# Another PSUM bank for the output sums of the state space, in a one-core ViT block

### What is the reference?

```
xz = x @ W_in + b_in;  xc, z = split(xz)
xc = silu(causal_conv(xc) + conv_b)                    # 4 taps, per channel
delta = softplus(xc @ W_dt + b_dt)[..., :8]
Bm, Cm = split((xc @ W_x + b_x)[..., 16:])             # input and output terms, 8 wide each
decay = exp(-delta);  xn = xc[..., :8]
h = h * decay_t[:, None, :] + B_t[:, None, :] * x_t[:, :, None]     # scan over 16 tokens
y_t = einsum('bj,bij->bi', C_t, h)
out = pad(y) * silu(z) @ W_out + b_out                 # and h + out is the residual
```

### Which lines change?

The output sums (C) go to bank 5 and the input sums stay in bank 3, each with a start flag and a semaphore of its own (`c_acc`, `b_acc`). VectorE waits for `b_acc` ahead of the first product and for `c_acc` only ahead of the second, which now signals `cz_ready`. The residuals of the four tiles use banks 6, 7, 0, 5 instead of 5, 6, 7, 0, and the last one, in bank 5, waits for `cz_ready`. TensorE's wait for `sz_ready` moves from behind the residuals to ahead of them.

```diff
--- before.py
+++ after.py
@@ -104,7 +104,7 @@
 
 
 T_BANK = (((4, 5), (2, 3)), ((1, 2), (7, 0)), ((1, 2), (5, 6)))
-H2_BANK = (5, 6, 7, 0)
+H2_BANK = (6, 7, 0, 5)
 PT_BANK = (5, 6, 6, 5)
 O_BANK = ((7, 0, 3, 4), (1, 2, 5, 6))
 X1_BANK = (7, 0, 3, 4)
@@ -298,7 +298,8 @@
             sem(n) for n in ("scattered", "xbT_ready", "hid_ready", "y_ready", "res_ready", "stored"))
         gathered = [sem(f"gathered{t}") for t in range(NT)]
         dve_step, pool_step = sem("dve_step"), sem("pool_step")
-        choice_added, xrep_acc, c_acc = sem("choice_added"), sem("xrep_acc"), sem("c_acc")
+        choice_added, xrep_acc, b_acc, c_acc = sem("choice_added"), sem("xrep_acc"), sem("b_acc"), sem("c_acc")
+        cz_ready = sem("cz_ready")
         comb_ready, comb_acc, rest_acc, rest_ready = (sem(n) for n in ("comb_ready", "comb_acc", "rest_acc", "rest_ready"))
         x1_ready, stats_ready = sem("x1_ready"), sem("stats_ready")
         var_ready, rstd_ready = sem("var_ready"), sem("rstd_ready")
@@ -604,20 +605,22 @@
 
 
                 pe.wait_ge(xc_ready, k + 1)
-                for q, (to, side, acc) in enumerate(((2, 0, st_acc), (3, 0, None), (3, 1, c_acc), (4, 0, xrep_acc))):
+                for q, (to, acc) in enumerate(((2, st_acc), (3, b_acc), (5, c_acc), (4, xrep_acc))):
                     if q == 3 and k > 0:
                         break
                     for u in range(U):
-                        ins = mm(bank[to][u * SS:(u + 1) * SS, side * UN:(side + 1) * UN],
+                        ins = mm(bank[to][u * SS:(u + 1) * SS, 0:UN],
                                  wst[:, k, q * SS:(q + 1) * SS], xc[:, k, u * UN:(u + 1) * UN],
-                                 start=(k == 0 and side == 0), stop=(k == KI - 1 or q == 3), skip_group_check=True,
+                                 start=(k == 0), stop=(k == KI - 1 or q == 3), skip_group_check=True,
                                  tile_position=(0, u * SS))
-                    if acc and (k == KI - 1 or q == 3):
+                    if k == KI - 1 or q == 3:
                         ins.then_inc(acc, 1)
 
             def residual(t):
 
                 pe.wait_ge(hb_ready, 1)
+                if H2_BANK[t] == 5:
+                    pe.wait_ge(cz_ready, 1)
                 mm(bank[H2_BANK[t]][:, 0:D], ident, h[:, t, :], start=True, stop=False)
 
             input_ready(0, 0)
@@ -636,9 +639,9 @@
             ins.then_inc(xz_acc, 1)
             for k in range(KI):
                 state(k)
+            pe.wait_ge(sz_ready, 1)
             for t in range(NT):
                 residual(t)
-            pe.wait_ge(sz_ready, 1)
             keep_warm(bank[1], WARM["scan"])
             pe.wait_ge(g_ready, 1)
             for t in range(NT):
@@ -1004,10 +1007,12 @@
                 ins.then_inc(conv_out, 1)
 
             dve.wait_ge(xrep_ready, 1)
-            dve.wait_ge(c_acc, 1)
+            dve.wait_ge(b_acc, 1)
             V.scalar_tensor_tensor(bx[:], bank[3][:, 0:UN], spt[:, SP_B:SP_B + 1], xrep[:], ALU.add, ALU.mult)
             dve.wait_ge(sz_ready, 1)
-            V.scalar_tensor_tensor(cz[:], bank[3][:, UN:2 * UN], spt[:, SP_C:SP_C + 1], sz[:], ALU.add, ALU.mult)
+            dve.wait_ge(c_acc, 1)
+            V.scalar_tensor_tensor(cz[:], bank[5][:, 0:UN], spt[:, SP_C:SP_C + 1], sz[:], ALU.add, ALU.mult).then_inc(
+                cz_ready, 1)
             dve.wait_ge(decay_ready, 1)
             step(V.memset(decay[:].rearrange("p (b t) -> p b t", b=UB)[:, :, 0:1], 0.0))
             step(V.tensor_tensor_scan(hs, decay[:], bx[:], 0.0, ALU.mult, ALU.add))
```

### Where does the old version spend its time?

The page is one execution under the profiler, slowest core; times in us unless marked ns, Lnnn a source line. Parts: engine busy times, 40 slices in busy tenths (PEclk is TensorE's granted clock), DMA queues, the critical chain, the costliest instruction groups (busy, mean ns, idle before and its releaser), DMA issues.

```text
span 136.0 us, 3373 instructions
## 1 busy us (share of the span) xinstructions
PE 126.0 (93%) x1429; PEld 96.8 (71%) x1429; DVE 62.6 (46%) x201; ACT 39.6 (29%) x98; POOL 26.0 (19%) x31
## 2 busy tenths in 40 slices
PE   6999599989999999998898799999999999999991
PEld 2799187455477667555464399888998888899880
DVE  2005847927812416867576872401460154261562
ACT  0041114771440051342622400261405501615000
POOL 0000400000895000000220077700007152020000
PEclk9999999999999999999999999999999999999999
DMA  4999989999500000000348999919301011003503
GB/s 98 357 297 353 234 310 412 411 467 400 195 0 5 5 2 5 5 5 0 137 149 268 414 422 388 396 57 180 104 0 57 30 36 58 0 0 116 150 0 116
DMA packets 11776, 22.57 MB, mean 166 GB/s; under 512 B 3057, under 2 KB 7842, under 8 KB 11730
## 3 DMA queue, kind: packets, MB, share of 16 engines
q1 hardware_dynamic: 9344, 19.25, 40.1%
q10 hardware_dynamic: 1698, 1.36, 3.5%
q0 software_dynamic: 720, 1.75, 3.5%
HBM read 19.43 MB, written 4.26 MB: 174 GB/s over the span
## 4 chain that ended last, share of the span: by engine, by line
PE 75%; DVE 16%; issue 2%; ACT 2%; POOL 2%; DVEq 0%; POOLq 0%; ACTq 0%
PE bank L847 12%; PE bank L827 10%; PE bank L553 8%; PE bank L832 6%; PE bank L659 6%; PE bank L794 5%; DVE conv L1000 4%; PE bank L576 4%; PE bank L676 4%; PE bank L852 3%; PE bank L667 2%; PE bank L858 2%; PE bank L745 2%; PE bank L597 2%; PE bank L734 2%
## 5 line engine op out<-in xcount | busy, mean ns | idle before, releaser
L540 ACT ACTIVATE hid<-bank,ppt 128x160 f32<-128x160 f32 x48 | 14.5, 401 | 33.4 <-PE bank L832 33.4
L553 PE MATMUL bank<-zeros 128*128 128x512 bf16 x77 | 22.1, 407 | 1.2 <-DVE zeros L975 1.2
L847 PE MATMUL bank<-pjw,hid 128*128 128x192 f32 x96 | 17.2, 330 | 0.0
L847 PEld LDWEIGHTS bank<-pjw,hid 128*128 128x128 f32 x96 | 15.4, 190 | 0.7 <-issue 0.7
L380 POOL TENSOR_TENSOR rstd<-ve,cst 128x2 f32<-128x2 f32 x6 | 4.3, 725 | 59.3 <-DVE ve L942 40.9
L1172 DVE TENSOR_TENSOR conv<-bank,pjb 128x192 f32<-128x192 f32 x10 | 3.6, 357 | 25.1 <-PE bank L847 23.2
L553 PEld LDWEIGHTS bank<-zeros 128*128 128x128 bf16 x77 | 7.2, 101 | 8.3 <-issue 1.9
L415 POOL DMA_INDIRECT choice_out<-conv,put x7 | 6.7, 958 | 26.8 <-DVE put L1152 13.6
L407 POOL DMA_INDIRECT slot_rows<-tokw,to_row x8 | 8.0, 997 | 9.7 <-DVE to_row L1119 7.6
L827 PE MATMUL bank<-ssm,fcw 128*128 128x160 f32 x60 | 9.2, 303 | 0.0
L827 PEld LDWEIGHTS bank<-ssm,fcw 128*128 128x128 f32 x60 | 8.4, 190 | 0.3 <-issue 0.3
(11 more groups left out here) (141 smaller groups left out, 186.4 us busy)
## 6 DMA issues: line engine op xcount, KB each, us to landing
fcw<-in_fc_w SPq DMA_DIRECT2D x8, 768.0 KB, 9.0
pjw<-in_pj_w SPq DMA_DIRECT2D x8, 576.0 KB, 10.9
pat<-in_patches SPq DMA_DIRECT2D x6, 256.0 KB, 4.5
slot_rows<-in_empty SPq DMA_DIRECT2D x1, 1300.0 KB, 16.2
pat<-slot_rows SPq DMA_DIRECT2D x7, 130.0 KB, 2.6
choice_out<-zeros SPq DMA_DIRECT2D x1, 768.0 KB, 17.5
pjb<-in_pj_b SPq DMA_DIRECT2D x1, 768.0 KB, 3.6
pat<-choice_out SPq DMA_DIRECT2D x4, 192.0 KB, 3.9
```

The source lines that it names most:

```text
L540: nc.scalar.activation(hid[:, e % HB, f, :], bank[2 * (e % 2) + m][:, n * CAP:(n + 1) * CAP], ACT.Gelu, bias=ppt[:, PP_FCB + e * KF + f:PP ...
L553: mm(to[:], zeros_b[:, 0:P], zeros_b[:], start=True, stop=True)
L847: ins = mm(to[:, 0:D], hid[:, first_e % HB, f, 0:P], pjw[:, first_e, f, :], start=(f == 0), stop=(f == KF - 1))
```

### How long did it take before?

| what | value |
| --- | --- |
| time, median of 3 runs (lowest to highest) | 138.09 us (138.06 to 143.71) |
| time of the profiled execution | 137.84 us |
| its span in the profile | 136.0 us |
| TensorE busy (matmul) | 126.0 us, 93% of the span |
| VectorE busy | 62.6 us, 46% |
| ScalarE busy | 39.6 us, 29% |
| chain that ended last, by engine | PE 75%, DVE 16%, issue 2%, ACT 2%, POOL 2% |

### What was predicted before the run?

The prediction took VectorE to bound the stage; its gain of about 0.4 us, cut by TensorE's residuals and fillers to 0.33 us, gave 138.09 - 0.33 = 137.76 us. It forecast 137.8 us, between 137.5 and 138.1 us.

### What happened to the run time?

Faster: a run takes 0.55% less time than it did.

In a comparison of 18 executions of each kernel the changed kernel took 137.59 us (median; 136.97 to 143.27) and the kernel before 137.99 us (137.46 to 143.71). The ratio is 0.9945, with a 95% interval of 0.9919 to 0.9972: a gain of 0.76 us, between 0.39 and 1.12 us (one minus the ratio, times 137.99).

What follows compares the result with a forecast made beforehand.

Steps and rivals of the forecast that it cites:

- What bounds the stage: At the last state pass and the products behind it: VectorE, not TensorE, sets the end where the change acts.
- VectorE's gain: On VectorE behind the earlier input-sums product: everything up to the gated product moves up by about 0.4 us.
- the first product's start: On VectorE: the input-sums product can start one third of the state pass sooner, at about 29.45 instead of 29.96 us.
- TensorE's cap: Ahead of the output projection: residuals and two fillers hold TensorE until 31.77 us, so the projection gains about 0.33 us.
- The new wait ahead of the last residual: On TensorE: the wait ends near 30.45 us, before TensorE comes to it at about 30.8, so it costs nothing.
- That the whole of it reaches the end: Behind the output projection: statistics, layer norm, transposes and attention run without slack, so the whole 0.33 us arrives.

### Why was the prediction right on the mechanism and short on the size?

The main cause of the gain is that VectorE takes the input sums while TensorE still makes the output sums. That brings the output projection forward by 0.39 us, from 3.78 to 3.39 us after the start of the last state pass (the twelve matmuls that close the state sums; the stretch from there to the projection is called the stretch below). With the banks of the change but that one start held back, the stretch was 3.81 us and the time ratio to before 1.0011 (0.9989 to 1.0033): the gain was gone.

- What bounds the stage. The prediction held that VectorE sets the end there, not TensorE, though TensorE is busy for 93% of the span. It does: undoing VectorE's early start alone took the gain away.
- VectorE's gain, forecast as about 0.4 us. Measured: 0.41 us at the second product, 0.39 us at the scan and at the gated product. Right. Only the first product's start missed: it was to come sooner by one third of the state pass (0.51 us) and came sooner by 0.43 us. That cost nothing visible, as the second product began 1.63 us into the stretch, the very moment at which the first had begun before the change.
- TensorE's cap, the step that fell. The prediction let residuals and two fillers hold TensorE until 31.77 us and so cut the gain from about 0.4 to 0.33 us. In the changed kernel the projection started 3.39 us after the state pass began, 0.05 us ahead of the end that the profile gives the last filler (31.99 against 31.45 + 0.59 = 32.04 us), and without the fillers it started at 3.40 us. The cap took nothing; the term should have been 0.39 us. The forecast had read the end of the last filler from the profile, where the ends of queued matmuls are modelled. In a kernel whose fillers did hold the projection, it started at 35.64 us against a modelled end of 35.71 us, and in the trace before the change the first residual starts at 29.78 us against a modelled end of 28.33 + 1.51 = 29.84 us for the state pass. With these 0.06 to 0.07 us taken off, TensorE would have been free 3.37 to 3.38 us into the stretch, just ahead of the projection at 3.39 us.
- The new wait ahead of the last residual, forecast as free. Right: residuals and fillers started 1.45 and 2.85 us into the stretch with and without it. The second product ends at 30.23 + 0.48 = 30.71 us, and the last of four residuals begins three quarters of the way from 30.05 to 31.45 us, where the fillers start, so at about 31.1 us (an estimate from these rows), and some 0.4 us are to spare. With VectorE's work made 2 us longer the wait did bind: TensorE stood 1.61 us there, and fillers queued behind it pushed the projection 1.6 us past the product it needed.
- That the whole of it reaches the end. Right: from the projection to the final adds it took 100.05 us before and 100.04 us after, and a stretch made 3.17 us longer than before made the time 3.1 us longer (2.6 to 3.6).
- The size of the measured gain. The cap accounts for 0.06 us of the miss and no more. The comparison gave 0.76 us (0.39 to 1.12), over twice the forecast 0.33 us. That the time of 137.59 us lay inside the forecast range all the same does not speak for the forecast gain: it is a median over all executions, and the two medians are 0.40 us apart. Of the 0.76 us the trace accounts for 0.39 us, the very edge of the interval. Timed again, the same kernel gave 1.0027 (0.997 to 1.0083), and without its two fillers it gave 0.9959 (0.994 to 0.9978); both intervals also hold 0.39 us (0.9972). No stage behind the projection is shorter, and none between the embedded patches and the last state pass (16.79 to 16.81 us in every trace, before the change and after). The rest is most likely scatter in the first stage, which moved the state pass of one kernel from 28.60 to 29.96 us between executions; that this scatter favoured the changed kernel in the first comparison is argued from those starts, not shown.

### What carries over to other kernels?

Two sums that share a PSUM bank and one semaphore also share their reader's start: the first waits for the second. Giving each a bank and a semaphore of its own is worth at most the time of the matmuls in between, when the reader is on the critical path (here 0.43 us at the reader and 0.39 us at the end of its chain). In a stretch like that, subtract times from an event just ahead of the change, since a few tenths of a microsecond drown in the scatter of the start. A wait put ahead of queued fillers is free only while what it waits for is early; once late, the fillers behind it are paid too. And a modelled end of queued matmuls should not carry a term of a few hundredths of a microsecond.

### What did the runs show of the hardware that was not expected?

- The start of the kernel scatters by more than the change is worth. In one execution of the changed kernel TensorE had finished its first matmuls and then waited 1.00 us for a transfer of patch weights that was issued at 3.09 us and landed 8.93 us later; in the kernel without fillers it took 7.72 us and the wait was 0.42 us, and in others TensorE did not wait for it at all. Even among those the first 32 patch matmuls took 6.01 us (before) and 6.27 and 6.48 us (changed) by their chains; what made that difference stays open.
- The granted clock can fall while TensorE is busy. In the profiled execution of the changed kernel TensorE was busy for all of the 11 us from 51 to 62 us, and yet the mean granted clock there was 0.53, near the lower of its two levels (1.2 of 2.4 GHz). The same work took longer by 104.17 - 100.04 = 4.13 us. The stretch ahead of it, from 28 to 51 us, ran at 1.00 with 22.04 of 23 us busy. Its second profile has the same fall. A mean granted clock of 0.963 or 0.964, with a time of 141.8 to 142.1 us, was recorded in 12 of 41 executions of the changed kernel, with and without its fillers (five of the 12 among the six of one repeat), and in none of the 50 executions on record with their clock in which the projection did not come sooner (the kernel before, the changed one with the early start held back, and the one with VectorE's work made longer). What sets the fall off, and whether the earlier projection makes it more likely, was not examined, and the ratios above say nothing of it.
